# A graph network's edge stage: target rows by DMA for three chunks of four, and the table zeroed in stages

## The chip, the cores and the metric

The kernel runs on one core of a Trainium2 chip. The metric is the device time of one launch in microseconds. Five engines matter: TensorE (PE, its weight loads shown as PEld), VectorE (DVE), ScalarE (ACT), GpSimd (POOL) and SyncE (SP), which only issues DMAs here. ACT and POOL can issue DMAs too. The engines run their own instruction streams and meet through semaphores.

## What is computed

100,000 nodes of 128 features, 50,000 edges of 48 features, sorted by target node `dst`. The edges' features are summed per target; the nodes and these sums go through a network of three layers; its result is added to the node twice over and the rows are normalized.

```python
dst = minimum((100000 * uniform(50000) ** 2.0).astype(int32), 99999)   # then sorted
agg = segment_sum(edge_attr_48, dst, num_segments=100000)
h = silu(concatenate([x, agg], axis=1) @ W1 + b1)
h = silu(h @ W2 + b2)
out = layernorm(x + x + h @ W3 + b3)
```

As `dst` is the square of a uniform draw, few edges end at high nodes and many at low ones.

## The kernel before

**Tiles.** The edges form 400 tiles of 125 edges, and eight tiles are a chunk, so there are 50 chunks. The tiles run from high targets to low ones, permuted within blocks of 16. The nodes form 200 groups of 500, also from high to low. A table `node_sums` in device memory holds 48 sums per node.

**The edge stage** goes over the chunks. Within a tile, edges with the same target are summed by a matmul with a 125x125 matrix `match` that says which edges have equal targets. To make it, each partition needs its own edge's target (a column, `t_col`) and the targets of all 125 edges of each tile along the free axis (a row, the same on all partitions). PE makes the rows: ACT prepares `select` (`select_chunk`, L750), and two matmuls per chunk (`spread_half`, L559, recorded at L564) bring 4 x 125 targets each to all partitions of a PSUM bank. DVE compares row and column (`match_half`, L933, recorded at L936). PE then multiplies `match` by the edges' features (`sum_chunk`, L579, recorded at L588), ACT writes the sums back over the edges (`store_sums`, L757, recorded at L759), and marks a column of each chunk ahead of time (`set_firsts`, L743, recorded at L746). PE makes the spread of chunk c + 2 between the compare and the sum of chunk c (`spread_next`, L567). DVE does setup parts between chunks (`setup_part`, L958, by the table CHUNK_PARTS): ranges of the tiles (chunks 2 to 5), their rows (7, 8), the groups that each tile reaches (12 to 15), and what each group needs (18, 21). Once per four chunks it picks the rows to which sums go (`choose_spare`, `choose_rows`).

**SP** loads the edges four chunks at a time (`load_edges`, L310; `load_four`, L339), and behind each four issues two of the 30 DMAs that zero the table from a zeroed piece of SBUF (`zero_table`, L317). Each of these covers a 30th of every partition's share of the table.

**POOL** makes constants and per-tile flags, splits the weights, waits until the whole table is zero (`table_zeroed`, L491), and then adds the tiles' sums into the table, one indirect DMA for each of 400 tiles, at most four in flight (`scatter_chunk`, L498, recorded at L519). `tiles_landed` counts them.

**The node stage** goes over the groups in steps. SP loads x three groups ahead (L364) and the group's sums `agg_in` four groups ahead (L376), after a wait until the tiles that the group needs have landed (`tiles_needed`, L373); `agg_in` holds four groups, x eight. All loads and stores are issued by SP in one order: for step s the x of group s+3, the sums of group s+4, the store of group s-9. PE transposes the sums of two groups at a time (L722), one step ahead of the first of them, and runs the layers with split operands (L639 to L688). Before the first step ACT rounds x of two groups (`round_x`, L797) and stores the sums of the last two chunks.

Of the kernel before, what the change touches and what calls it, by code (L numbers as in the profile page):

```python
# [61 lines left out]
ZERO_PER_FOUR = 2  # L62
# [5 lines left out]
CHUNK_PARTS = {2: (0,), 3: (1,), 4: (2,), 5: (3,), 7: (4,), 8: (5,), 12: (6,), 13: (7,), 14: (8,), 15: (9,),  # L68
# [5 lines left out]
WARM_UP = 12  # L74
NORM_OPS = 16
# [48 lines left out]
def build_gnn(nc, xT, edge_rows, target_cols, target_rows, W1, b1, W2, b2, W3, b3, out):  # L124
# [9 lines left out]
    with ExitStack() as ctx:  # L134
# [7 lines left out]
        table = nc.dram_tensor("node_sums", (nodes + spare_rows, EDGE_DIM), F32, kind="Internal").ap()  # L142

# [27 lines left out]
        tile_min, tile_max = sb("tile_min", [chunks, CHUNK]), sb("tile_max", [chunks, CHUNK])  # L171
        conflict = sb("conflict", [1, tiles], I32)
# [15 lines left out]
        y_rows = sb("y_rows", [NODES_P, RING, NODES_J, NODE_DIM])  # L188
# [29 lines left out]
        halves = [slice(n * HALF * EDGE_TILE, (n + 1) * HALF * EDGE_TILE) for n in range(2)]  # L218
        min_row, max_row = within(x_flat, 0, 1, (tiles,)), within(x_flat, tiles, 1, (tiles,))
# [7 lines left out]
        to_spare = within(x_flat, RING * GROUP - tiles, EDGE_TILE, (tiles,))  # L227
        zeros = out_rows[:].rearrange("p g j c -> p (g j c)")
# [15 lines left out]
        zeros_made, table_zeroed = sem("zeros_made"), sem("table_zeroed")  # L244
# [14 lines left out]
        firsts_set, cols_ready = sem("firsts_set"), sem("cols_ready")  # L259
        summed, sums_stored = sem("summed"), sem("sums_stored")  # L260
# [21 lines left out]
        zero_dmas = ZERO_PARTS + 1  # L282
        assert zeros_n % (2 * ZERO_PARTS) == 0 and zero_cols >= spare_rows * EDGE_DIM // 128 and ZERO_PER_FOUR * (chunks // 4) <= ZERO_PARTS
# [21 lines left out]
        def _(sp):  # L305
# [9 lines left out]
            node_part = flat[0:nodes * EDGE_DIM].rearrange("(p z) -> p z", p=128)  # L315

            def zero_table(k):  # L317
                sp.dma_start(node_part[:, bass.ds(k * (2 * zero_cols), 2 * zero_cols)]
                             .rearrange("p (t z) -> p t z", t=2),
                             zeros[:, 0:zero_cols].rearrange("p (o z) -> p o z", o=1)  # L320
                             .to_broadcast([128, 2, zero_cols])).then_inc(table_zeroed, 16)
# [4 lines left out]
            for dst, src in ((w1x_raw[:], W1[0:NODE_DIM, :]),  # L326
# [10 lines left out]
                .then_inc(table_zeroed, 16)  # L337

            def load_four(i, zeros):  # L339
# [7 lines left out]
            with sp.Fori(1, chunks // 4) as i:  # L347
                load_four(i, ZERO_PER_FOUR)
# [3 lines left out]
            for k in range(ZERO_PER_FOUR * (chunks // 4 - 1), ZERO_PARTS):  # L352
                zero_table(k)
# [62 lines left out]
        def _(pool):  # L416
            nc.gpsimd.memset(ident[:], 0.0).then_inc(ident_made, 1)
            nc.gpsimd.memset(w1e_raw[:], 0.0).then_inc(w1e_cleared, 1)
# [54 lines left out]
            nc.gpsimd.tensor_tensor(below[:, 1, :], below[:, 0, :], above[:, 2, :], ALU.add).then_inc(pool_setup, 1)  # L473
            pool.wait_ge(pool_setup, 13)
# [16 lines left out]
            pool.wait_ge(table_zeroed, 16 * zero_dmas)  # L491
# [6 lines left out]
            def scatter_chunk(c, b, first=False):  # L498
# [8 lines left out]
                pool.wait_ge(copied_out, 2 * c + 2)  # L507
                for u in range(CHUNK):
# [43 lines left out]
        def _(pe):  # L552
# [6 lines left out]
            def spread_half(c, b, n):  # L559

                if n == 0:
                    pe.wait_ge(selected, c + 1)
# [4 lines left out]
            def spread_next(c, b):  # L567

                for n in range(2):
                    pe.wait_ge(matched, 2 * c + n + 1)  # L570
                    spread_half(c + 2, b, n)
# [20 lines left out]
            for c in range(2):  # L592
                for n in range(2):
# [4 lines left out]
                    spread_half(c, c, n)  # L598
            for c in range(2 + PART_CHUNKS):
                spread_next(c, c % 2)  # L600
# [141 lines left out]
        def _(act):  # L742
# [7 lines left out]
            def select_chunk(c, b):  # L750

                if not isinstance(c, int) or c > 1:
                    act.wait_ge(spread, 2 * c - 2)
# [27 lines left out]
            select_chunk(2, 0)  # L781
            for c in range(4):
                set_firsts(c + 2, (c + 2) % 4)
                select_chunk(c + 3, 1 - c % 2)
                store_sums(c, c % 2)
            with act.Fori(1, chunks // 4) as i:
                for k in range(4):
                    set_firsts(4 * i + k + 2, (k + 2) % 4)
                    select_chunk(4 * i + k + 3, 1 - k % 2)
                    store_sums(4 * i + k, k % 2)  # L790

# [109 lines left out]
        def _(dve):  # L901
# [31 lines left out]
            def match_half(c, b, n):  # L933

                dve.wait_ge(spread, 2 * c + n + 1)
                nc.vector.tensor_tensor(  # L936
                    match[b][:, n * HALF:(n + 1) * HALF, :],
                    t_row_ps[2 * b + n][0:EDGE_TILE, 0:HALF * EDGE_TILE].rearrange("p (u e) -> p u e", u=HALF),
                    t_col[:, bass.ds(c * CHUNK, CHUNK)][:, n * HALF:(n + 1) * HALF]
# [3 lines left out]
            def match_chunk(c, b, parts=(), chosen=None):  # L943
# [3 lines left out]
                match_half(c, b, 0)  # L947
                if chosen:
                    choose_spare(*chosen[:2])
                match_half(c, b, 1)  # L950
# [7 lines left out]
            def setup_part(k):  # L958
# [15 lines left out]
                elif k < 12:  # L974
                    h = k - 10
                    dve.wait_ge(reach_rowed, 1)
                    ins = nc.vector.tensor_reduce(need_col[:, h:h + 1], bank[6 + h][0:g_half, 0:chunks], AX_X, ALU.max)
                else:
# [5 lines left out]
            match_chunk(0, 0)  # L984
# [5 lines left out]
            match_chunk(1, 1)  # L990
# [5 lines left out]
            for c in range(2, unrolled):  # L996
                match_chunk(c, c % 2, CHUNK_PARTS.get(c, ()), chosen.get(c))
            with dve.Fori(unrolled // 4, chunks // 4) as i:
                for k in range(4):
                    match_chunk(4 * i + k, k % 2, chosen=(4 * i - CHOSEN, CHOSEN, i + (3 - unrolled // 4)) if k == 1 else None)  # L1000
            blocks = 2 + chunks // 4 - unrolled // 4
            match_chunk(chunks - 2, 0)
            match_chunk(chunks - 1, 1, chosen=(chunks - 2 - CHOSEN, CHOSEN, blocks + 1))
# [272 lines left out]
```

## Time and profile before

| | |
|---|---|
| median of 3 runs | 1539.64 us (1539.37 to 1540.18) |
| profiled execution | 1539.69 us, span 1537.90 us |
| PE busy | 1521.3 us, 99% |
| DVE busy | 1380.1 us, 90% |
| ACT busy | 1334.3 us, 87% |
| POOL busy | 941.2 us, 61% |
| edge stage, by PE's last sum matmul | to about 122 us |

Times of rows are from the start of the span. In the timeline a row gives start, duration, engine, line, operation, output and input tile and a count; what stands in brackets is the idle time before it and what ended it. DMA times to landing are from issue to completion.

### The profile page before, as it was taken

The page shows a single profiled execution, that of the slowest core. Times are in us where ns is not written, and L with a number is a line of the kernel's source. Part 1 is how long each engine was busy: PE and PEld are TensorE (multiplying, and loading weights), DVE is VectorE, ACT ScalarE, POOL GpSimd, SP SyncE. Part 2 cuts the span into 40 slices and gives each one's busy share as a digit, 9 for nine tenths or more (in the row PEclk, how much of TensorE's full clock was granted, in tenths as well). Part 3 has the DMA queues.
Part 4 walks back from the last instruction along what each step waited for, and adds up shares of the span by engine and source line. Part 5 has one row for each costly group of instructions (what it writes and reads, how often), then busy time and mean ns, then how long its engine had stood idle before and what let it go on. Part 6 is the DMA issues. An engine that isn't in the chain of part 4 may idle for free.

```text
span 1537.9 us, 34102 instructions
## 1 busy us (share of the span) xinstructions
PE 1521.3 (99%) x7768; PEld 1294.0 (84%) x7768; DVE 1380.1 (90%) x3583; ACT 1334.3 (87%) x2162; POOL 941.2 (61%) x567
## 2 busy tenths in 40 slices
PE   9999999999999999999999999999999999999996
PEld 8998888888888888888888888888888888888885
DVE  6666899999999999999999999999999999899997
ACT  3337899999999999999999999999999999999997
POOL 5337788778878877887887787878887400000003
PEclk9999999999999999999999999999999999999998
DMA  9964355555555545555554555555555433333332
GB/s 299 339 185 83 57 96 98 93 100 93 99 94 100 96 94 95 101 94 96 94 99 93 100 93 99 94 99 92 100 94 99 89 92 83 90 83 92 82 83 81
DMA packets 339212, 163.16 MB, mean 106 GB/s; under 512 B 273410, under 2 KB 306400, under 8 KB 339180
## 3 DMA queue, kind: packets, MB, share of 16 engines
q1 hardware_dynamic: 172780, 152.28, 36.8%
q0 software_dynamic: 166400, 10.51, 13.4%
q8 instruction: 14, 0.23, 0.1%
q14 instruction: 18, 0.15, 0.0%
HBM read 81.66 MB, written 80.19 MB: 105 GB/s over the span
## 4 chain that ended last, share of the span: by engine, by line
PE 98%; DVE 1%; ACT 0%; issue 0%; POOL 0%; DVEq 0%; ACTq 0%; POOLq 0%
PE bank L675 12%; PE bank L676 12%; PE bank L677 12%; PE l_both L647 6%; PE l_both L639 6%; PE l_both L648 6%; PE bank L660 6%; PE l_both L640 6%; PE bank L659 6%; PE l_both L641 6%; PE bank L661 6%; PE bank L688 6%; PE bank L588 5%; PE bank L722 3%; PE l_both L564 1%; PE bank L564 1%
## 5 line engine op out<-in xcount | busy, mean ns | idle before, releaser
L519 POOL DMA_INDIRECT node_sums<-sums_out,rows_out x400 | 846.5, 2116 | 219.6 <-issue 213.9
L1086 DVE TENSOR_TENSOR h_lo<-h,h_hi 128x500 fp32r<-128x500 f32 x400 | 269.6, 689 | 54.9 <-ACT h_hi L819 53.3
L675 PE MATMUL bank<-h_hi,w_hi 128*128 128x500 f32 x800 | 311.2, 389 | 0.0
L676 PE MATMUL bank<-h_lo,w_hi 128*128 128x500 f32 x800 | 311.2, 389 | 0.0
L677 PE MATMUL bank<-h_hi,w_lo 128*128 128x500 f32 x800 | 310.6, 388 | 0.0
L814 ACT ACTIVATE h<-bank,b_col 128x500 f32<-128x500 f32 x400 | 269.7, 674 | 39.2 <-PE bank L677 34.3
L1159 DVE TENSOR_TENSOR h_lo<-h,h_hi 128x1000 fp32r<-128x1000 f32 x200 | 241.1, 1206 | 26.9 <-ACT h_hi L860 22.3
L819 ACT ACTIVATE h_hi<-h 128x500 fp32r<-128x500 f32 x400 | 249.3, 623 | 17.9 <-ACT h L814 4.2
L851 ACT ACTIVATE h<-l_both 128x1000 f32<-128x1000 f32 x200 | 201.3, 1007 | 56.2 <-PE l_both L648 48.6
L860 ACT ACTIVATE h_hi<-h 128x1000 fp32r<-128x1000 f32 x200 | 207.2, 1036 | 2.6
L1130 DVE TENSOR_SCALAR out_rows<-y_rows,mean,rstd 125x128 f32<-125x128 f32 x573 | 203.3, 413 | 0.0
L1110 DVE BATCH_NORM_STATS2 stats<-y_rows 125x6 f32<-125x128 f32 x784 | 181.9, 280 | 0.0
L536 POOL TENSOR_SCALAR out_rows<-y_rows,mean,rstd 125x128 f32<-125x128 f32 x4 | 4.1, 1032 | 287.8 <-DMA out<-out_rows 287.8
L677 PEld LDWEIGHTS bank<-h_hi,w_lo 128*128 128x128 f32 x800 | 150.9, 189 | 31.0
L676 PEld LDWEIGHTS bank<-h_lo,w_hi 128*128 128x128 f32 x800 | 150.2, 188 | 30.5
L675 PEld LDWEIGHTS bank<-h_hi,w_hi 128*128 128x128 f32 x800 | 150.2, 188 | 30.4
L639 PE MATMUL l_both<-x_hi,w1x_hi 128*128 128x500 f32 x400 | 172.2, 431 | 0.3 <-ACT h L851 0.3
L659 PE MATMUL bank<-h_hi,w_hi 128*128 128x500 f32 x398 | 162.7, 409 | 0.0
L647 PE MATMUL l_both<-aggT,w1e_hi 112*128 112x500 f32 x400 | 157.0, 392 | 0.2 <-DVE aggT L1153 0.2
L648 PE MATMUL l_both<-aggT,w1e_lo 112*128 112x500 f32 x400 | 155.5, 389 | 0.0
L640 PE MATMUL l_both<-x_lo,w1x_hi 128*128 128x500 f32 x400 | 155.1, 388 | 0.0
L660 PE MATMUL bank<-h_lo,w_hi 128*128 128x500 f32 x398 | 154.9, 389 | 0.0
(126 smaller groups left out, 2871.5 us busy)
## 6 DMA issues: line engine op xcount, KB each, us to landing
x_in<-xT SPq DMA_DIRECT2D x200, 250.0 KB, 4.8
out<-out_rows SPq DMA_DIRECT2D x192, 250.0 KB
node_sums<-out_rows SPq DMA_DIRECT2D x30, 625.0 KB, 8.5
agg_in<-node_sums SPq DMA_DIRECT2D x200, 93.8 KB
edges<-edge_rows SPq DMA_DIRECT2D x50, 196.0 KB, 6.0
node_sums<-sums_out,rows_out POOLq DMA_INDIRECT x400, 4.7
out<-y_rows SPq DMA_DIRECT2D x8, 240.0 KB
yT<-target_rows SPq DMA_DIRECT2D x2, 195.3 KB
```

The costliest lines, as they stand in the source:

```text
L519: nc.gpsimd.indirect_dma_start(table, bass.IndirectOffsetOnAxis(ap=rows_out[:, b, u:u + 1], axis=0), sums_out[:, b, u, :], None, bounds_ch ...
L639: nc.tensor.matmul(o, w1x_hi[:, cols], x_hi[:, d, :], start=True, stop=False)
L640: nc.tensor.matmul(o, w1x_hi[:, cols], x_lo[:, d, :], start=False, stop=False)
L647: nc.tensor.matmul(o, w1e_hi[:, cols], aggT[:, d, :], start=False, stop=False)
L648: nc.tensor.matmul(o, w1e_lo[:, cols], aggT[:, d, :], start=False, stop=True).then_inc(l1_done, 1)
L659: nc.tensor.matmul(o, w3_hi[:, t, :], h2_hi[:, d, t, :], start=(t == 0), stop=False)
L675: nc.tensor.matmul(o, w2_hi[:, t, cols], h1_hi[:, d, t, :], start=(t == 0), stop=False)
L676: nc.tensor.matmul(o, w2_hi[:, t, cols], h1_lo[:, d, t, :], start=False, stop=False)
L677: last = nc.tensor.matmul(o, w2_lo[:, t, cols], h1_hi[:, d, t, :], start=False, stop=(t == HALVES - 1))
L814: nc.scalar.activation(h2[:, m, :], l2_ps[m][:, 0:GROUP], ACT.Silu, bias=b2_col[:, m:m + 1]).then_inc(h2_ready, 1)
L819: nc.scalar.activation(h2_hi[:, d, m, :], h2[:, m, :], ACT.Copy).then_inc(h2_hi_ready, 1)
L1086: nc.vector.tensor_tensor(h2_lo[:, d, m, :], h2[:, m, :], h2_hi[:, d, m, :].bitcast(F32), ALU.subtract).then_inc(h2_lo_ready, 1)
```

## The change

Three things change.

1. PE spreads, and ACT selects, only for chunks 0 to 3 and every fourth chunk after them (4, 8, ..., 48). The other 34 chunks compare with rows in SBUF: SP loads them with a DMA that reads a chunk's 1000 targets once for each of 128 partitions, into one of three slots (two in `y_rows`, made 128 partitions wide, and one in the upper part of `out_rows`; free in the edge stage). Such a load waits until the chunk four earlier has been compared. The compare is then between integers.
2. SP no longer zeroes the table behind the edge loads. At the start it zeroes the spare rows, the top three of 30 parts (nodes from 90,000, 20 groups), now contiguous parts of the table, and an extra piece `zero_part` in device memory, ahead of edges 4 to 7. The other 27 parts are zeroed by three DMAs of nine parts each, which ACT issues after its last chunk in the loop (47) and ahead of `round_x`; they copy `zero_part`, device memory to device memory.
3. POOL waits at the start for the top parts alone, and per chunk for those stages that its lowest target needs; DVE finds that target in a setup part at chunk 9, and POOL makes the wait's numbers in four operations. SP waits for all stages before it loads the sums of group 19.

```diff
+ROW_SLOTS = 3
+ZERO_STAGES = (3, 9, 9, 9)
 ...
+            def load_row(c, n):
+                sp.wait_ge(matched, 2 * c - 6)
+                sp.dma_start(rows_wide[n], target_rows[bass.ds(c, 1), :, :].rearrange("c u e -> c (u e)")
+                             .to_broadcast([128, CHUNK * EDGE_TILE])).then_inc(row_landed[n], 16)
 ...
+            zero_to(zero_part.rearrange("o z -> (o z)"), part_zeroed)
+            for k in range(*stage_parts[0]):
+                zero_to(flat[k * part_size:(k + 1) * part_size], top_zeroed)
+            with sp.Fori(1, chunks // 4) as i:
                 for k in range(4):
                     sp.wait_ge(edges_landed[k], 16 * i)
                     load_edges(4 * i + k, k)
-                for n in range(zeros):
-                    zero_table(ZERO_PER_FOUR * (i - 1) + n)
+                for k in range(1, 4):
+                    load_row(4 * i + k, k - 1)
 ...
+            load_row(chunks - 1, 0)
 ...
+                    if not s.in_loop and s.group(4) == 2 * RING + 3:
+                        for stage in range(1, len(ZERO_STAGES)):
+                            sp.wait_ge(stage_zeroed[stage], STAGE_DONE)
 ...
-            pool.wait_ge(table_zeroed, 16 * zero_dmas)
+            pool.wait_ge(zero_steps, len(ZERO_STAGES))
+            pool.wait_ge(top_zeroed, 16 * (1 + ZERO_STAGES[0]))
 ...
+                for stage, need in enumerate(needs, 1):
+                    pool.wait_ge(stage_zeroed[stage], need)
+                    pool.sem_inc(stages_seen, 1)
 ...
                 for k in range(4):
-                    spread_next(4 * i + k, k % 2)
+                    if k == 2:
+                        spread_next(4 * i + k, k % 2, i + 5)
                     sum_chunk(4 * i + k, k % 2)
 ...
+            act.wait_ge(part_zeroed, 16)
+            for stage in range(1, len(ZERO_STAGES)):
+                at, to = stage_parts[stage]
+                act.dma_start(flat_table[at * part_size:to * part_size].rearrange("(e t z) -> e t z", e=16, t=to - at),
+                              zero_part.rearrange("o (e z) -> e o z", e=16)
+                              .to_broadcast([16, to - at, part_size // 16])).then_inc(stage_zeroed[stage], 16)
 ...
+                if k == 0 or isinstance(i, int) and i == 0:
+                    dve.wait_ge(spread, 2 * c + n + 1 if isinstance(i, int) and i == 0 else 2 * i + n + 7)
+                    row, col = t_row_ps[2 * b + n][0:EDGE_TILE, 0:HALF * EDGE_TILE], t_col
+                else:
+                    if n == 0:
+                        dve.wait_ge(row_landed[k - 1], 16 * i)
+                    row, col = rows_wide[k - 1][0:EDGE_TILE, halves[n]], targets
```

## Rows read from the trace of the kernel before

**Rows 1.** The page, first part: busy time of each engine.
```profile
PE 1521.3 (99%) x7768; PEld 1294.0 (84%) x7768; DVE 1380.1 (90%) x3583; ACT 1334.3 (87%) x2162; POOL 941.2 (61%) x567
```
**Rows 2.** Chain of waits, 98 to 126 us: start, duration, what.
```profile
100.75 0.52 PE l_both L564 x2
101.26 1.68 PE bank L588 x16
...
116.66 5.21 PE bank L588 x48
```
**Rows 3.** DMA view, 30 to 60 us: packets, then issues with us to landing.
```profile
DMA packets 5430, 10.15 MB, mean 338 GB/s; under 512 B 463, under 2 KB 2932, under 8 KB 5427
...
node_sums<-out_rows SPq DMA_DIRECT2D x8, 625.0 KB, 8.6
edges<-edge_rows SPq DMA_DIRECT2D x20, 196.0 KB, 6.2
```
**Rows 4.** DMA view, 92 to 122 us.
```profile
x_in<-xT SPq DMA_DIRECT2D x2, 250.0 KB, 3.1
```
**Rows 5.** Timeline, DVE, 100 to 130 us.
```profile
101.02 0.68 DVE L936 TENSOR_TENSOR h<-bank,x_in 125x500 f32<-125x500 f32 x1 [0.94 <-PE bank L588]
...
102.55 0.18 DVE L930 TENSOR_TENSOR scatter_rows<-go_spare,targets 125x32 f32 x1
...
105.42 1.26 DVE L936 TENSOR_TENSOR h<-bank,x_in 125x500 f32<-125x500 f32 x2 [0.94 <-PE bank L588]
...
128.30 0.68 DVE L1008 TENSOR_TENSOR x_lo<-x_in,x_hi 128x500 fp32r<-128x500 f32 x1
```
**Rows 6.** Groups of DVE, 8 to 94 us: count, busy us, mean ns, idle before.
```profile
L972 DVE TENSOR_REDUCE reach_max<-y_rows 50x50 f32<-50x400 f32 x4 | 3.5, 864 | 0.0
L962 DVE TENSOR_REDUCE tile_min<-yT 50x4 f32<-50x500 int32 x2 | 1.3, 656 | 0.0
...
L966 DVE COPY x_in<-bank 1x400 f32<-1x400 f32 x2 | 1.1, 556 | 0.2 <-PE bank L608 0.2
```
**Rows 7.** Timeline: two DMA issues of SP; POOL's first step after its table wait.
```profile
21.34 1.00 SPq L318 DMA_DIRECT2D node_sums<-out_rows  x2
...
97.78 0.50 POOL L502 COPY sums_out<-edges 125x384 f32<-125x384 f32 x1 [46.26 <-issue]
```
**Rows 8.** Timeline, ACT, end of the edge stage.
```profile
118.86 1.12 ACT L797 ACTIVATE x_hi<-x_in 128x500 fp32r<-128x500 f32 x2
...
121.89 0.50 ACT L759 ACTIVATE edges<-bank 125x392 f32<-125x392 f32 x1 [1.27 <-PE bank L588]
```
**Rows 9.** DMA view: 62.6-63.7, 63.7-64.8 (two), 64.8-65.9; last 34.2-35.5 us.
```profile
q1 hardware_dynamic: 242, 0.45, 106.7%
...
q1 hardware_dynamic: 186, 0.40, 95.7%
q8 instruction: 1, 0.02, 6.2%
...
q1 hardware_dynamic: 180, 0.42, 104.9%
...
DMA packets 128, 0.29 MB, mean 220 GB/s; under 512 B 6, under 2 KB 42, under 8 KB 127
```
**Rows 10.** DMA view, 19.5 to 20.5 us, zeroing alone: packets, MB, share.
```profile
q1 hardware_dynamic: 164, 0.39, 102.1%
```
**Rows 11.** DMA view, 105.9 to 106.3 us, a load of agg alone.
```profile
q1 hardware_dynamic: 130, 0.02, 30.2%
```
**Rows 12.** Timeline, SP's issues at the start of the node stage.
```profile
121.48 0.86 SPq L376 DMA_DIRECT2D agg_in<-node_sums  x1
122.40 0.91 SPq L364 DMA_DIRECT2D x_in<-xT  x1
```
**Rows 13.** Timeline, PE: transposes of the sums of groups 2 and 3, 4 and 5.
```profile
128.58 0.59 PE L722 MATMUL bank<-ident,agg_in 125*128 125x125 f32 x4
...
140.33 0.59 PE L722 MATMUL bank<-ident,agg_in 125*128 125x125 f32 x4
```

More of the change, by code:

```diff
@@ L74 @@
 WARM_UP = 12
+ROW_SLOTS = 3
+ZERO_STAGES = (3, 9, 9, 9)
+STAGE_DONE = 17
 NORM_OPS = 16
@@ L171, in build_gnn @@
         tile_min, tile_max = sb("tile_min", [chunks, CHUNK]), sb("tile_max", [chunks, CHUNK])
+        chunk_min, zero_flag = sb("chunk_min", [1, chunks]), sb("zero_flag", [1, len(ZERO_STAGES) - 1, chunks])
+        zero_need = sb("zero_need", [1, len(ZERO_STAGES) - 1, chunks], I32)
         conflict = sb("conflict", [1, tiles], I32)
@@ L218, in build_gnn @@
         halves = [slice(n * HALF * EDGE_TILE, (n + 1) * HALF * EDGE_TILE) for n in range(2)]
+        wide_flat, out_flat = y_wide[:].rearrange("p g j c -> p (g j c)"), out_rows[:].rearrange("p g j c -> p (g j c)")
+        row_len = CHUNK * EDGE_TILE
+        rows_wide = [within(wide_flat, 0, 128, (row_len,)), within(wide_flat, row_len, 128, (row_len,)),
+                     within(out_flat, OUT_RING * NODES_J * NODE_DIM - row_len, 128, (row_len,))]
+        rows_wide = [r.bitcast(I32) for r in rows_wide]
+        assert OUT_RING * NODES_J * NODE_DIM - row_len >= zero_cols
         min_row, max_row = within(x_flat, 0, 1, (tiles,)), within(x_flat, tiles, 1, (tiles,))
@@ L227, in build_gnn @@
         to_spare = within(x_flat, RING * GROUP - tiles, EDGE_TILE, (tiles,))
+        flat_table = table.rearrange("n c -> (n c)")
         zeros = out_rows[:].rearrange("p g j c -> p (g j c)")
@@ L259, in build_gnn @@
         firsts_set, cols_ready = sem("firsts_set"), sem("cols_ready")
+        row_landed = [sem(f"row_landed{n}") for n in range(ROW_SLOTS)]
+        stage_zeroed = [sem(f"stage_zeroed{n}") for n in range(len(ZERO_STAGES))]
+        top_zeroed, part_zeroed, chunk_mins, zero_steps = (
+            sem("top_zeroed"), sem("part_zeroed"), sem("chunk_mins"), sem("zero_steps"))
+        stages_seen = sem("stages_seen")
         summed, sums_stored = sem("summed"), sem("sums_stored")
@@ L280, in build_gnn @@
         last_stored, act_scaled = sem("last_stored"), sem("act_scaled")
-        zero_dmas = ZERO_PARTS + 1
-        assert zeros_n % (2 * ZERO_PARTS) == 0 and zero_cols >= spare_rows * EDGE_DIM // 128 and ZERO_PER_FOUR * (chunks // 4) <= ZERO_PARTS
+        assert zeros_n % (2 * ZERO_PARTS) == 0 and zero_cols >= spare_rows * EDGE_DIM // 128 and sum(ZERO_STAGES) == ZERO_PARTS
+        stage_parts = [(ZERO_PARTS - sum(ZERO_STAGES[:n + 1]), ZERO_PARTS - sum(ZERO_STAGES[:n]))
+                       for n in range(len(ZERO_STAGES))]
+        stage_top = [to * nodes // ZERO_PARTS for at, to in stage_parts]
+        top_groups = (nodes - stage_top[1]) // GROUP
+        assert all(to * nodes % ZERO_PARTS == 0 for at, to in stage_parts) and top_groups >= 2 * RING + 4
         front = [Step(0, s, groups) for s in range(-4, 2 * RING)]
@@ L351, in _ @@
                 load_edges(chunks - 2 + k, k)
-            for k in range(ZERO_PER_FOUR * (chunks // 4 - 1), ZERO_PARTS):
-                zero_table(k)
+            load_row(chunks - 1, 0)
             def step(s):
@@ L417, in _ @@
             nc.gpsimd.memset(ident[:], 0.0).then_inc(ident_made, 1)
+            for stage in range(1, len(ZERO_STAGES)):
+                pool.sem_inc(stage_zeroed[stage], 1)
             nc.gpsimd.memset(w1e_raw[:], 0.0).then_inc(w1e_cleared, 1)
@@ L473, in _ @@
             nc.gpsimd.tensor_tensor(below[:, 1, :], below[:, 0, :], above[:, 2, :], ALU.add).then_inc(pool_setup, 1)
+            pool.wait_ge(chunk_mins, 1)
+            for stage in range(1, len(ZERO_STAGES)):
+                nc.gpsimd.tensor_scalar(zero_flag[:, stage - 1, :], chunk_min[:], float(stage_top[stage]), STAGE_DONE - 1.0,
+                                        ALU.is_lt, ALU.mult).then_inc(zero_steps, 1)
+            pool.wait_ge(zero_steps, len(ZERO_STAGES) - 1)
+            nc.gpsimd.tensor_scalar(zero_need[:], zero_flag[:], 1.0, None, ALU.add).then_inc(zero_steps, 1)
             pool.wait_ge(pool_setup, 13)
@@ L507, in scatter_chunk @@
                 pool.wait_ge(copied_out, 2 * c + 2)
+                needs = [pool.value_load(zero_need[0:1, stage - 1, bass.ds(c, 1)], min_val=1, max_val=STAGE_DONE)
+                         for stage in range(1, len(ZERO_STAGES))]
+                for stage, need in enumerate(needs, 1):
+                    pool.wait_ge(stage_zeroed[stage], need)
+                    pool.sem_inc(stages_seen, 1)
                 for u in range(CHUNK):
@@ L597, in _ @@
                         pe.wait_ge(top_rounded, 1)
-                    spread_half(c, c, n)
+                    spread_half(c, c, n, c + 1)
             for c in range(2 + PART_CHUNKS):
-                spread_next(c, c % 2)
+                if c < 2 or c % 4 == 2:
+                    spread_next(c, c % 2, c + 3 if c < 2 else 5 + c // 4)
                 sum_chunk(c, c % 2)
@@ L748, in set_firsts, with select_chunk @@
                     .then_inc(firsts_set, 1)
-            def select_chunk(c, b):
+            def select_chunk(c, b, spreads=0):
                 if not isinstance(c, int) or c > 1:
-                    act.wait_ge(spread, 2 * c - 2)
+                    act.wait_ge(spread, spreads)
                 nc.scalar.activation(select[:, b, :], pick[:, bass.ds(c, 1)].to_broadcast([128, EDGE_TILE]),
@@ L780, in _ @@
             set_firsts(1, 1)
-            select_chunk(2, 0)
+            select_chunk(2, 0, spreads=2)
             for c in range(4):
                 set_firsts(c + 2, (c + 2) % 4)
-                select_chunk(c + 3, 1 - c % 2)
+                if c < 2:
+                    select_chunk(c + 3, 1 - c, spreads=4 + 2 * c)
                 store_sums(c, c % 2)
@@ L788, in _ @@
                     set_firsts(4 * i + k + 2, (k + 2) % 4)
-                    select_chunk(4 * i + k + 3, 1 - k % 2)
+                    if k == 1:
+                        select_chunk(4 * i + 4, 0, spreads=2 * i + 8)
                     store_sums(4 * i + k, k % 2)
+            act.wait_ge(part_zeroed, 16)
+            for stage in range(1, len(ZERO_STAGES)):
+                at, to = stage_parts[stage]
+                act.dma_start(flat_table[at * part_size:to * part_size].rearrange("(e t z) -> e t z", e=16, t=to - at),
+                              zero_part.rearrange("o (e z) -> e o z", e=16)
+                              .to_broadcast([16, to - at, part_size // 16])).then_inc(stage_zeroed[stage], 16)
             def round_x(s):
@@ L996, in _ @@
             for c in range(2, unrolled):
-                match_chunk(c, c % 2, CHUNK_PARTS.get(c, ()), chosen.get(c))
+                match_chunk(c // 4, c % 4, c % 2, CHUNK_PARTS.get(c, ()), chosen.get(c))
             with dve.Fori(unrolled // 4, chunks // 4) as i:
                 for k in range(4):
-                    match_chunk(4 * i + k, k % 2, chosen=(4 * i - CHOSEN, CHOSEN, i + (3 - unrolled // 4)) if k == 1 else None)
+                    match_chunk(i, k, k % 2, chosen=(4 * i - CHOSEN, CHOSEN, i + (3 - unrolled // 4)) if k == 1 else None)
             blocks = 2 + chunks // 4 - unrolled // 4
-            match_chunk(chunks - 2, 0)
-            match_chunk(chunks - 1, 1, chosen=(chunks - 2 - CHOSEN, CHOSEN, blocks + 1))
+            match_chunk(chunks // 4, 0, 0)
+            match_chunk(chunks // 4, 1, 1, chosen=(chunks - 2 - CHOSEN, CHOSEN, blocks + 1))
             def x_rest(s):
```

56 lines of the change are left out of this document (29 added, 27 removed).

## The prediction

> **What bounds the kernel now.** The page's first part is read first: PE is busy in 99% of the span [rows 1]. That says only that the bound must be looked for on PE, stage by stage. The chain of waits around the end of the edge stage comes next: it stays on PE, and each chunk is two pieces, 1.68 us of the eight sum matmuls (L588) and 0.52 us of the two spreads (L564) that bring the target rows of a later chunk into PSUM, 2.20 us together; the last three chunks have no spread and stand as one piece of 5.21 us. At 116.66 + 5.21 = 121.87 us the last sum ends, called T here, and the node stage follows [rows 2]. In it PE is limited by its own matmuls, so what the edge stage gains or what holds up the first groups arrives at the end undiminished. The DMA view of the edge stage shows the second limit: 338 GB/s, with one zeroing DMA landing 8.6 us and one edge load 6.2 us after issue [rows 3], while a 250 KB load of x on a quiet queue lands in 3.1 us [rows 4]. All hardware queues are full until the table is zero.
>
> **Own time.** The profiled execution took 1539.69 us with a span of 1537.90, so 1.79 us lie around the span; the median of the runs is 1539.64. The sum is made against 1539.7.
>
> **The spreads (removed).** Chunks 5 to 7, 9 to 11, up to 45 to 47, and 49 lose their spread: 11 x 3 + 1 = 34 pieces of 0.52 us [rows 2], 17.7 us of PE's path if nothing else is late. A block of four chunks would go from 4 x 2.20 = 8.80 to 4 x 1.68 + 0.52 = 7.24 us. The 34 selects that go from ACT were hidden behind PE and are worth nothing.
>
> **DVE, late next.** Two compares take 1.26 us back to back, and DVE waits 0.94 us for PE's sum [rows 5]. That cover shrinks to 0.42 us. Chunks with extra work need more: a quarter of the reach maximum is 0.86 us, a tile range 0.66, a row copy 0.56 [rows 6]; the new minimum at chunk 9 is bounded by 0 and 0.86 and taken at 0.56, the other one-partition operation. With 0.1 us of handover a chunk with the reach part takes 2.2 us, so three of the spared spreads (13 to 15) are lost, 1.6 us; chunks 5, 7, 9 and 21 lose 0.2 to 0.4 each, 1.2 us. Choosing rows stretches one compare pair per block to 102.73 - 101.02 = 1.71 us [rows 5], 0.1 us over with the handover. Together 3 us. The compare itself reads SBUF instead of PSUM; the x remainder, which reads SBUF, costs 0.68 us for the same 500 columns against 0.68 for a compare [rows 5], so nothing changes there.
>
> **The row loads (added).** Each is 128 x 4000 B = 0.512 MB, three per block with four edge loads of 0.201 MB: 2.34 MB. At 338 GB/s [rows 3] that is 6.9 us, under 7.24 us but close. The other bound is a loop: a slot's load waits for the compare four chunks earlier, then comes the issue (0.5 us [rows 7]), the landing and the next compare pair (1.35). With the landing of x plus 0.25 MB more, 3.1 + 0.7 = 3.8 us, that is 5.7 us and free; with the 6.2 us of a full queue it is 8.1, and with 8.6 us it is 10.5 us per block. I take 7.5 us, nearer the free end, as the queue is no longer full of zeros: 0.25 x 11 = 3 us lost; the bounds are 0 and, from 10.5, some 36 us. Behind the waiting row load in SP's order stand the next four edge loads; they are issued five chunks ahead and tolerate it.
>
> **Start.** SP now issues four zeroing DMAs (2.56 MB, 7.6 us at that rate) ahead of edges 4 to 7, where it had only the spare rows. ACT's marks for chunk 4 and, behind them on ACT, the store of chunk 2 wait for that landing; it falls at about 17 to 18 us, when PE sums chunk 3. I take 2 us, bounds 0 and 7.6.
>
> **POOL.** Four small operations (1 us) come before the weight split; the stage waits hold POOL's scatters from chunk 2 on. The scatter of the first 16 tiles starts earlier than its 97.78 us [rows 7] and lies beside the edge stage; by the draw of dst in the reference those 16 tiles serve the first 15 groups, so POOL's wait is not the first to be felt. Nothing is taken.
>
> **End of the edge stage.** ACT issues the three stage DMAs after the store of chunk 47, ahead of the two x roundings (1.12 us) and the last stores. At 0.5 to 0.9 us each [rows 7, 12] this is 1.5 to 2.7 us, of which ACT's 1.27 us of idle time [rows 8] covers part: 1 us lost, bounds 0 and 2. So the edge stage gives 17.7 - 3 - 3 - 2 - 1 = 9 us (8.7).
>
> **The stage DMAs (moved into the node stage).** 27 of 30 parts, 17.3 MB, used to lie under PE's sums; now they start at about T - 1, DRAM to DRAM, as three DMAs of 16 rows with nine runs of 40,000 B in each: 27 runs per engine if one row goes to one engine. What does such a run do to the loads beside it? Where the saturated hardware queue meets one 16 KB instruction packet, that packet takes 6.2% of the 16 engines over 1.1 us, one engine (6.25%) for all of it, and the share of q1 falls from 106.7% to 95.7% and is back at 104.9% after it [rows 9]: the queue's packets on that engine stood still rather than shared it. By the price of the zeroing packets (164 in 1 us at 102.1%, 100 ns for 2.4 to 2.5 KB [rows 10]) 40,000 B are 1.6 us; by the instruction packet (1.1 us for 16 KB) 2.6 us. So the stages need 44 to 70 us. I take 50, nearer the zeroing packets, which have the same target, plus what gets in between.
>
> In that time the loads of the node stage pass a few at a time. The load of agg is 500 runs of 192 B, and uses 30% of the engines [rows 11], five, so 100 runs on each; with one run let through per stage run, only 27 of them pass in the whole time. The loads of x and agg for groups 0 to 3 are issued before the stages start (SP needs some 1.8 us per group [rows 12]); agg 4 waits for the first transpose, about T, and so comes in behind. PE needs groups 4 and 5 at their transpose, 140.33 - 121.87 = 18.5 us after T [rows 13]. The stages end near T - 1 + 50, then agg 4, x 4 and agg 5 take some 5 us: T + 54. PE stalls for 54 - 18.5 = about 36 us; with 44 us of stages 30, with 70 us 56, and with group 3 missed too some 12 more (the transpose of 2 and 3 is due 6.7 us after T). If runs do share an engine finely, the stall is 0. Who stands behind: PE's layers 2 and 3 of the groups in hand, then everything.
>
> The Trainium skill speaks against the change here: by "DMA: Bandwidth & Descriptors", section "Queues, rings and completion order", each DMA engine goes round its queues and drains a whole packet of one before it takes the next. By that rule the stall comes, and the sum is the forecast; by a fine sharing of bytes it would be the first rival. The row on the instruction packet agrees with the rule.
>
> **Sum.** 1539.7 - 9 + 36 = 1567 us. In this case alone: 1550 to 1590.
>
> **Rivals.** (1) *The stages pass beside the loads.* For it: the page shows no case of 40,000 B runs, and only five of 16 engines carry agg. Against: the instruction packet. Then the gain of the edge stage stands: 1539.7 - 9 = 1531, from 1523 to 1537. It decides once agg 4 and 5 land within 18.5 us of T. (2) *The row loads become the bound.* The 128 copies read the same 4000 B, which nothing in the trace does; the slowest stretch of a full queue moved 220 GB/s [rows 9]. 2.34 MB at that rate are 10.6 us per block, 1.8 over today's 8.80: 11 x 1.8 = 20 us later, less the other terms, about 1556, without any stall in the node stage. It decides above 8.80 us per block. (3) *The gain is hidden anyway*: landings of about 6.2 us make the block 8.1 us, which gives 7 us back, and start, DVE and end take them: 1539, without a stall.
>
> **How the numbers follow.** Stall 0.42, rival 1 0.38, rival 2 0.10, rival 3 0.10. The measurement tells about 0.2% (3 us) from no change. Faster 0.39 (rival 1 and a little of 3), same 0.08 (most of rival 3), slower 0.53 (stall, rival 2, the rest). Cases of both signs hold most of the chance, so the range goes from rival 1 to the stall with 70% of its sizes: 1525 to 1586, and leaves out 2 in 10.
>
> **What would show it.** In the chain of waits of the changed kernel the 0.52 us piece should stand once per four chunks, and blocks should last 7.2 to 8.1 us; compares that wait for the row DMA would show rival 2 or 3. T should be near 113 us. After T the transpose L722 should wait for agg, by 30 us or more in one or two pieces, while packets over 8 KB fill the DMA view; if L722 never waits, the forecast is wrong in its largest term and the time is near 1531. If the transposes wait for POOL's scattered tiles instead, the place of the stall is right and its cause is not.

## The result: 1598.6 us, and the profile after

The changed kernel took 1598.55 us (median of 4 runs, 1597.75 to 1599.83) against 1539.76 us of the kernel before on the same chip: ratio 1.0385, 95% interval 1.0372 to 1.0398, some 59 us slower. The forecast of 1567 us had the direction, but the time lies above its range (1525 to 1586).

The page of the changed kernel, its first part, the DMA queues, the group of ACT's x rounding, and the DMA issues (us to landing last):

```profile
span 1598.0 us, 34628 instructions
PE 1522.8 (95%) x7700; PEld 1295.6 (81%) x7700; DVE 1389.9 (87%) x3584; ACT 1327.8 (83%) x2127; POOL 957.0 (60%) x571
...
q10 hardware_dynamic: 480, 17.28, 3.2%
...
L856 ACT ACTIVATE x_hi<-x_in 128x500 fp32r<-128x500 f32 x200 | 122.3, 612 | 50.6 <-DMA x_in<-xT 48.3
...
node_sums<-zero_part ACTq DMA_DIRECT2D x3, 5625.0 KB, 38.2
y_wide<-target_rows SPq DMA_DIRECT2D x23, 500.0 KB, 4.6
```

PE is as busy in microseconds as in [rows 1], but idle for 75 us of the span instead of 17. q10 is new: the three stage DMAs in a queue of ACT's, 480 packets. ACT idles 48.3 us before one x_in. Two stretches hold the loss.

**The edge stage got longer, not shorter.** The chain of waits at its end (start, duration, what), to be laid beside [rows 2]:

```profile
100.15 0.52 PE l_both L611 x2
100.66 3.43 PE bank L635 x32
104.09 0.13 issue
104.22 1.94 PE bank L635 x16
...
108.23 0.51 PE l_both L611 x2
```

The spread is there once in four chunks, as the change says, and a block lasts 108.23 - 100.15 = 8.08 us against 8.80. Yet the stage ends later. When the sums of some chunks end, read from the trace's matmuls (us from the span's start; the last column is T):

```
chunk            3     5    10    12    22    35    47    49
before        18.8  23.1  35.8  40.2  63.3  91.9 118.3 121.9
after         17.7  30.5  51.6  55.1  77.8 104.1 128.3 131.9
```

By chunk 10 the kernel is 15.8 us behind; then it gains some 0.6 us per block, and ends 10.0 us late. The timeline and the windows (PE, PEld, DVE, ACT, POOL busy us with counts, PEclk, DMA share, GB/s) of that start:

```profile
8.48 3.23 SPq L345 DMA_DIRECT2D node_sums<-out_rows  x3
...
12.12 3.75 SPq L338 DMA_DIRECT2D edges<-edge_rows  x4
...
22.55 0.22 ACT L795 ACTIVATE edges<-first_bits 125x8 f32<-125x8 f32 x1 [8.23 <-DMA edges<-edge_rows]
...
23.29 7.22 PE L635 MATMUL bank<-edges,h 125*125 125x98 f32 x32 [5.56 <-ACT edges L795]
```
```profile
20.00:30.00 10.00, 6.65 (x31) 6.52 (x31) 3.02 (x5) 2.13 (x8) 2.38 (x2) 0.52 0.95 342
30.00:40.00 10.00, 10.00 (x65) 9.56 (x65) 3.57 (x6) 1.20 (x4) 10.00 (x10) 0.50 0.55 187
40.00:50.00 10.00, 10.00 (x48) 9.82 (x47) 7.21 (x7) 2.07 (x7) 9.92 (x9) 0.50 0.33 104
50.00:60.00 10.00, 9.38 (x78) 9.03 (x77) 8.88 (x13) 2.66 (x9) 9.42 (x7) 0.94 0.68 219
```

SP issues the early zeroing DMAs up to 11.7 us and only then edges 4 to 7, whose landing ACT's marks (L795) await, so PE waits 5.56 us, from 17.7 to 23.3 us. Within that wait the granted clock falls to 0.50, TensorE's level of 1.2 GHz, and stays there to about 51 us; the 32 sums of two chunks take 7.22 us where the chain above has 3.43.

**The stop in the node stage.** SP's and ACT's issues and PE's first instruction after the stop, from the timeline (start, duration):

```profile
123.39 1.02 SPq L409 DMA_DIRECT2D agg_in<-node_sums  x1
...
126.36 0.88 SPq L409 DMA_DIRECT2D agg_in<-node_sums  x1
...
128.62 2.61 ACTq L847 DMA_DIRECT2D node_sums<-zero_part  x3
...
129.07 0.86 SPq L409 DMA_DIRECT2D agg_in<-node_sums  x1
129.98 50.45 SPq L394 DMA_DIRECT2D x_in<-xT  x1
...
187.72 1.07 PE L771 MATMUL bank<-ident,agg_in 125*128 125x125 f32 x4 [48.29 <-issue]
```

PE stops from 139.4 to 187.7 us at the transpose of the sums of groups 2 and 3 (L771, L722 in [rows 13]). SP's next issue, a load of x, stands for 50.45 us; that its queue was full is inferred, as no row names it. The DMA view of 140 to 160 us and of 160 to 180 us (packets, MB, share) shows why:

```profile
q10 hardware_dynamic: 181, 6.60, 100.1%
q1 hardware_dynamic: 55, 0.01, 0.3%
...
q10 hardware_dynamic: 182, 6.64, 98.4%
q0 software_dynamic: 182, 0.01, 1.4%
q1 hardware_dynamic: 56, 0.01, 0.5%
```

Of the 181 packets of q10, 165 are runs of 40,000 B (6.60 MB) and 16 are semaphore writes of 4 B. Each of 16 engines so moves 165 / 16 = 10.3 runs in 20 us, 1.94 us each. The load of agg lies on some five engines ([rows 11]: 30.2% of 16), which let 55 / 5 = 11 of its packets pass, spread over the whole window; POOL's queue q0 passes 182 beside 182 of q10. The queues take turns, about one packet each, whatever its size: 100 packets of 192 B per engine wait behind a large one every time. This agrees with the rule that the prediction cites from the Trainium skill, "DMA: Bandwidth & Descriptors", section "Queues, rings and completion order".

Together: 10.0 us at T and 48.3 us of stop are 58.3 of the 60.1 us between the spans. The other 1.8 us fit the clock: up to 191.1 us it is at the 1.2 GHz level, and PE's first matmuls after the stop take 0.61 to 0.77 us instead of 0.39.

### The profile page after: what moved, and what is told of

Read it like the earlier page. It is cut to its first block, busy times and chain, and to the rows that moved or that the text cites. A ratio compares the mean times of both kernels' runs of the same rounds, so it can differ in the third digit from the quotient of the medians.

```text
span 1598.0 us, 34628 instructions
## 1 busy us (share of the span) xinstructions
PE 1522.8 (95%) x7700; PEld 1295.6 (81%) x7700; DVE 1389.9 (87%) x3584; ACT 1327.8 (83%) x2127; POOL 957.0 (60%) x571
## 4 chain that ended last, share of the span: by engine, by line
PE 92%; another core or an unknown queue 3%; DVE 1%; DMA 1%; SPq 1%; issue 1%; ACT 0%; ACTq 0%; DVEq 0%
PE bank L726 11%; PE bank L724 11%; PE bank L725 11%; PE l_both L696 6%; PE l_both L688 6%; PE l_both L690 6%; PE l_both L697 6%; PE bank L708 6%; PE bank L710 6%; PE l_both L689 6%; PE bank L709 6%; PE bank L737 5%; PE bank L635 5%; PE bank L771 3%; DMA y_wide<-target_rows 1%
## 5 line engine op out<-in xcount | busy, mean ns | idle before, releaser
L725 PE MATMUL bank<-h_lo,w_hi 128*128 128x500 f32 x800 | 310.1, 388 | 0.0
L1202 DVE TENSOR_SCALAR out_rows<-y_wide,mean,rstd 125x128 f32<-125x128 f32 x573 | 197.9, 408 | 0.0
L1182 DVE BATCH_NORM_STATS2 stats<-y_wide 125x6 f32<-125x128 f32 x784 | 182.1, 281 | 0.0
L1080 DVE TENSOR_TENSOR x_lo<-x_in,x_hi 128x500 fp32r<-128x500 f32 x200 | 135.9, 680 | 49.7 <-ACT x_hi L856 49.7
L725 PEld LDWEIGHTS bank<-h_lo,w_hi 128*128 128x128 f32 x800 | 150.5, 188 | 31.6
L856 ACT ACTIVATE x_hi<-x_in 128x500 fp32r<-128x500 f32 x200 | 122.3, 612 | 50.6 <-DMA x_in<-xT 48.3
L690 PE MATMUL l_both<-x_hi,w1x_lo 128*128 128x500 f32 x400 | 155.6, 389 | 0.0
```

The costliest lines, as they stand in the source:

```text
L690: nc.tensor.matmul(o, w1x_lo[:, cols], x_hi[:, d, :], start=False, stop=False)
L725: nc.tensor.matmul(o, w2_hi[:, t, cols], h1_lo[:, d, t, :], start=False, stop=False)
```

## The experiments

The kernel before took 1544.1 us beside the first four runs, 1543.4 beside the next four and 1543.3 beside the last two. Versions f, i, k and l were run 10, 9, 5 and 5 times, the others once. Where chunks end in each (us; rows of the two kernels are above). The expectations read T from another zero, 0.2 to 0.3 us higher: their 119.9 and 125.7 are the 119.5 and 125.5 here.

```
chunk            3     5    10    12    22    35    47    49
b_runs_4000   17.6  30.8  46.4  50.5  83.5 109.6 134.0 137.5
c_start       18.4  21.9  33.2  36.7  65.5  91.5 115.8 119.5
d_awake       18.1  29.5  40.7  44.2  75.8 101.8 126.1 129.6
e_rows_alone  18.1  25.6  41.0  45.1  77.9 110.8 144.5 148.0
f_start_steps 17.8  21.3  32.6  36.1  66.2  97.8 122.0 125.5
g_pool_late   18.2  21.7  33.0  36.5  58.0  89.5 113.8 117.3
h_four        18.4  21.9  33.2  36.7  65.3  91.4 115.7 119.2
i_both        17.3  20.8  32.1  35.6  57.6  93.7 118.0 121.5
k_mixed       17.7  21.2  32.5  36.9  60.1  86.1 110.4 113.9
l_mixed_four  17.8  21.2  32.5  36.9  60.1  85.3 107.7 111.2
```

**b_runs_4000: the stage DMAs in runs of a tenth of the size.**

```diff
-  flat_table[...].rearrange("(e t z) -> e t z", e=16, t=to - at)
+  flat_table[...].rearrange("(e t z) -> e t z", e=16, z=1000)
 ...
```

> The changed kernel with its three stage DMAs cut into runs of 4,000 B in place of 40,000 B (270 runs per engine in place of 27, the same 17.3 MB). Theory (each engine takes one packet of each queue in turn, whatever its size; in the changed kernel's trace 55 of SP's packets pass in 20 us beside 181 stage packets, which is one for one on the five engines that carry agg): 100 runs of agg then pass beside 100 small stage runs, some 17 us, so the stall of 48 us before the second transpose falls to between 5 and 20 us and the time to 1555 to 1575. Rival (17.3 MB simply fill the engines, whatever their runs): the stall stays near 45 us and the time near 1597. Second rival (a whole DMA's share of an engine is one packet): as the first. The edge stage is the same in each, its last sum near 131.9 us.

1600.9 us, 56.8 above the kernel before beside it, where the changed kernel was 58.8 above: hardly a gain. PE's waits in the node stage, ACT's issues, and the queues from 140 to 160 us:

```profile
PE l_both L688 <- DVE x_lo L1080: 23.9, 1, 23.9
PE bank L771 <- issue: 17.8, 1, 17.8
```
```profile
134.23 26.17 ACTq L847 DMA_DIRECT2D node_sums<-zero_part  x3
```
```profile
q10 hardware_dynamic: 1539, 6.09, 86.4%
q1 hardware_dynamic: 587, 0.39, 8.1%
```

Turns of one packet hold here too. q1's 587 packets are 398 of 192 B (agg, 80 on each of five engines), 159 of 2,000 B (x, 10 on each of 16) and 30 semaphore writes, so some 92 to 96 lie on each of the five, beside 1539 / 16 = 96 of q10. Ten times as many packets of loads pass.

The stop is 41.7 us in two pieces, of different kinds. The 17.8 us at the transpose of groups 4 and 5 are a wait for agg, within the 5 to 20 us of the theory: SP gets about one group through in 20 us where PE wants one in 7. The 23.9 us before it are not: ACT's own issue of the three DMAs stands for 26.17 us (2.61 in the changed kernel), and `round_x`, for which DVE and PE wait, comes behind it on ACT. The expectation priced the turns and left out the engine that issues. T is later too (137.5), by 5.7 us at chunk 22 already and so not by this edit: the same edge stage can differ by that much between two traces.

**c_start: the early zeroing DMAs go behind blocks 1 to 5** of edges and rows, so edges 4 to 7 are issued first.

```diff
+  load_block(1)
 ...
   sp.dma_start(flat[nodes * EDGE_DIM:]...)          # spare rows
   for k in range(*stage_parts[0]):
+      load_block(2 + k - stage_parts[0][0])
       zero_to(flat[k * part_size:(k + 1) * part_size], top_zeroed)
+  load_block(5)
+  zero_to(zero_part...)
 ...
```

> The changed kernel with the early zeroing DMAs moved behind the loads of edges and rows, one per block of four chunks (blocks 1 to 5); the stage DMAs are untouched. Theory (edges 4 to 7 and row 5 wait behind 2.6 MB of zeros, PE stands still, and its clock is granted at half from 20 to 50 us): no stop at chunk 4, the granted clock stays at 1.0, the last sum ends at 112 to 118 us in place of 131.9, and with the stall of some 48 us left the time is 1580 to 1586. Rival (the row loads themselves are what is slow at the start): chunk 5 still waits for its row by 5 us or more and the last sum ends after 125 us, the time stays above 1590.

1588.1 us, 44.0 above before; T = 119.5, later than the 112 to 118 expected. Chunks 4 to 9 take 1.75 us each but for the 3.83 at chunk 6, as before, and by chunk 12 the kernel is 3.5 us ahead. The stop of 49.4 us is untouched. But between chunks 12 and 22 it takes 28.8 us against 23.2, which neither theory held. DVE and POOL in that stretch, by the timeline:

```profile
44.53 6.86 DVE L1008 TENSOR_TENSOR h<-y_wide,targets 125x500 f32<-125x500 int32 x4
...
58.03 2.04 DVE L987 SCALAR_TENSOR_TENSOR go_spare<-edges,first_over,x_in 125x128 f32<-125x128 f32 x1
...
44.46 3.25 POOL L510 TENSOR_SCALAR x_in<-x_in 1x1200 f32<-1x1200 f32 x1
```

Four compares of 0.67 us take 6.86 us while POOL makes its conflict flags. That the compare is now between integers is not the reason: the choice of rows at 58.03, all f32 in SBUF, takes 2.04 us beside POOL's weight split. In the kernel before, where POOL idles then, the same instruction takes 0.43 us:

```profile
56.82 0.43 DVE L922 SCALAR_TENSOR_TENSOR go_spare<-edges,first_over,x_in 125x128 f32<-125x128 f32 x1
```

That led to g and k.

**d_awake: matmuls of the identity before chunks 4 and 5**, 26 and 8 of them, fill PE's wait; the late edges stay.

> The changed kernel with 26 matmuls of the identity (into a bank that is not in use) ahead of the wait for chunk 4's sum and 8 ahead of chunk 5's, so that PE works where it stood still; all waits on DMAs stay. Theory (of the 15.6 us lost by chunk 10, some 6 to 7 are the wait and the rest is the clock at half that follows it): the granted clock stays at 1.0 from 20 to 50 us, the last sum ends 7 to 10 us earlier, at 122 to 125 us, and the time is 1588 to 1592. Rival (PE is held up by data there, and the clock only shows it): nothing changes, 1597 to 1600.

1599.0 us, 54.9 above before; T = 129.6 against the 122 to 125 expected, so a miss in total. The window of 20 to 30 us:

```profile
20.00:30.00 10.00, 9.96 (x98) 9.74 (x97) 3.51 (x6) 2.50 (x9) 1.85 (x1) 1.00 0.95 343
```

The clock stays at 1.00 and chunk 10 ends at 40.7 instead of 51.6: 10.9 us of the late start were the clock, and the remaining 4.9 above before the late edges themselves. From chunk 10 to 22 the kernel then takes 35.0 us against 27.6 of before, in the same stretch as c_start.

**e_rows_alone: rows from DMA, but the whole table zeroed in the edge stage by SP**, two parts per four chunks, no stages.

> The row loads alone: the changed kernel with the whole table zeroed by SP in the edge stage, two DMAs behind each four edge loads and eight at its end, as before; no stage DMAs, and POOL waits for all of it. Theory (the rows fit the queue only because the zeros are gone): 46 MB in the edge stage at about 340 GB/s are 135 us, blocks take 9.5 to 11.5 us, the last sum ends at 130 to 150 us, no stall of tens of us in the node stage unless POOL's late start holds up the first groups; 1555 to 1585. Rival (rows are cheap, only the moved zeroing costs): blocks stay near 8.1 us and the time is below 1540.

1606.6 us, above the expected range; T = 148.0. The DMA view from 70 to 130 us:

```profile
q1 hardware_dynamic: 8714, 19.82, 103.4%
...
y_wide<-target_rows SPq DMA_DIRECT2D x12, 500.0 KB, 9.1
```

Edges, rows and zeros of a block are 2.34 + 1.28 = 3.62 MB, which at the 331 GB/s of this stretch need 10.9 us; rows land after 9.1 us. So rows and early zeros don't go together: here rival 2 is real. PE then waits 29.5 us for agg, because POOL starts to scatter only at 158.33, when the last zeros have landed.

**f_start_steps: c_start with the stages' 27 parts issued by SP**, two in each of the first 14 node steps, in runs of 4,000 B.

```diff
+  if not s.in_loop and s.ring_no == 0 and 0 <= s.off < 2 * RING:
+      for stage, k in later[2 * (s.off - 0):2 * (s.off - 0 + 1)]:
+          zero_later(stage, k)                      # sp.dma_start
 ...
-  act.dma_start(...)                                # the three stage DMAs
```

> c_start again, but the 27 parts of the stages are issued one by one by SyncE, two in each of the first 14 steps of the node stage, in runs of 4,000 B, instead of three at once by ScalarE ahead of the first steps. Theory (what stops the first steps is that 17.28 MB wait in a second queue that takes turns with the loads, packet for packet): with little standing in a second queue at a time the 49 us stop of c_start is gone, no idle time of TensorE there is over 10 us, the edge stage ends at 119 to 121 as in c_start, and the time is 1537 to 1550. Rival (the stages' bytes themselves have to be paid, in and out of the 16 DMA engines, wherever they are issued): the 38 us that they took come back as waits in the first 14 steps, 1560 to 1585.

1538.8 us against 1543.4: ratio 0.9970, interval 0.9957 to 0.9983. PE's largest wait from 118 to 260 us is now

```profile
PE l_both L704 <- ACT h L920: 0.3, 1, 0.3
```

The same 17.3 MB are zeroed in the same stage, with x landing in 7.3 us, and PE waits for none of it: the bytes were not the price. From T to the end of the span f takes 1415.4 us, the kernel before 1416.1. Smaller runs alone don't do it (b); which of the spacing and SP's own queue does wasn't tried apart. T = 125.5 missed the 119 to 121, in a profiled execution of 1542.7 us where the median is 1538.8: from chunk 12 to 26 the held compares stop PE, and its clock falls to 0.73 over 50 to 75 us.

**g_pool_late: c_start, with POOL's flags and weight split begun only after the compares of chunk 24.**

```diff
   pool.wait_ge(dve_setup, ROWS_DONE)
+  pool.wait_ge(matched, 48)
```

> c_start again, but GpSimd begins its flags and the split of the weights only after the compares of chunk 24, some 30 us later. Theory (a compare with both operands in SBUF is held for as long as a GpSimd instruction that reads SBUF runs, and the other way round): chunks 13 to 22 lose their long compares (steps of 1.75 to 2.4 us, 17 and 20 as before the change), chunk 22 ends 4 us or more earlier than in c_start, at 61 to 62; compares of over 1.2 us then show at chunks 24 to 38, where GpSimd works now, and cost part of it again: the edge stage ends at 115 to 119.9. Rival (the compares are long there because their row lands late, or is written meanwhile, or because of VectorE's other reductions): long compares and the 6 us step of chunk 17 stay where they are, and the edge stage ends at 119.9.

1586.2 us. The slow stretch moved with POOL. Chunk 22 ends at 58.0 instead of 65.5, 5.3 us ahead of before; from chunk 24 to 36 the kernel loses again, and T = 117.3. DVE and POOL just after chunk 24's compares:

```profile
63.59 2.09 DVE L1009 TENSOR_TENSOR h<-y_wide,targets 125x500 f32<-125x500 int32 x2
65.61 2.91 DVE L1009 TENSOR_TENSOR h<-out_rows,targets 125x500 f32<-125x500 int32 x2
68.44 1.25 DVE L1009 TENSOR_TENSOR h<-l_both,x_in 125x500 f32<-125x500 f32 x2
...
63.70 4.28 POOL L508 TENSOR_TENSOR x_in<-x_in 1x399 f32<-1x399 f32 x3
68.07 3.56 POOL L511 TENSOR_SCALAR x_in<-x_in 1x1200 f32<-1x1200 f32 x1
```

Compares whose rows lie in y_wide or out_rows are stretched; the pair that reads l_both, in PSUM, takes its 1.25 us beside a POOL instruction of 3.56 us.

**h_four: f with four compare buffers from chunk 24 on.**

> f_start_steps again, but from chunk 24 on the compares write to four buffers in turn instead of two, so that VectorE may be two chunks further ahead of TensorE. Theory (the 2.07 us of a chunk without a spread are compare plus handover, since a compare can't start before the sum two chunks earlier is done): a block of four chunks falls from 8.1 to 7.4 us, the edge stage ends 3 to 4 us earlier than in f_start_steps, at 116, and the time is 3 to 4 us shorter. Rival (VectorE itself, or SyncE's loads of rows, need 8.1 us for a block): blocks stay at 8.1 and the time stays.

1537.4 us, within the 1536.6 to 1542.7 of f's runs, and not by the theory: a block stays at 8.09 us. T = 119.2 is that of c (119.5), whose code up to chunk 24 is the same; f's trace lost more there. The second compare of a block now waits for its row, and in its middle for the choice of rows, which needs a stored sum:

```profile
98.56 0.68 DVE L1014 TENSOR_TENSOR h<-y_wide,targets 125x500 f32<-125x500 int32 x1 [1.30 <-DMA y_wide<-target_rows]
100.47 0.27 DVE L992 SCALAR_TENSOR_TENSOR go_spare<-edges,first_over,x_in 125x32 f32 x1 [1.23 <-ACT edges L825]
```

**i_both: h with g's delay.**

> f_start_steps with the four buffers of h_four and the late GpSimd of g_pool_late. If both theories hold, the edge stage ends at 111 to 116 and the time is 4 to 9 us below f_start_steps, so 0 to 0.6% below the kernel before. If GpSimd's late work costs the late compares what it cost the early ones, the edge stage ends no earlier than in h_four.

1539.4 us, ratio 0.9974 (0.9956 to 0.9993), T = 121.5, both short of what the two theories promised: POOL's late work meets rows from chunk 24 on (5.3 us for chunk 29, 5.7 for 33), so moving it gains nothing over f.

**k_mixed: f, with chunks 12 to 23 fed by spreads as in the kernel before.**

```diff
+  by_spread = [c for c in range(chunks) if c < 4 or 12 <= c < 24 or c % 4 == 0]
 ...
-  if k == 0 or isinstance(i, int) and i == 0:       # row from PSUM
+  if k == 0 or isinstance(i, int) and c in turn:    # turn: place of c in by_spread
```

> f_start_steps again, but chunks 12 to 23, beside which GpSimd makes its flags and splits the weights, take their rows from TensorE's spreads as in the kernel before, so that their compares read one operand from PSUM; no row of these chunks is loaded. Theory (only compares with both operands in SBUF are held by GpSimd): no compare of chunks 12 to 23 takes over 0.75 us, these chunks take the 2.2 us (17 and 20: 2.8) of before, some 27 us in all instead of the 33 of f_start_steps, TensorE's clock stays whole, and the edge stage ends at 113 to 117 instead of 125.7; the time is 5 to 10 us below the kernel before (0.3 to 0.65%). Rival (GpSimd holds VectorE whatever the compare reads, the kernel before escaping it only by its other timing): long compares stay in chunks 13 to 22 and the edge stage ends at 120 or later.

1531.7 us, ratio 0.9925 (0.9912 to 0.9939), T = 113.9 as expected; the 11.6 us gained on before are a little more than the 5 to 10 expected. Compares (ns min/median/max) of c_start, then of k_mixed:

```profile
L1008 DVE TENSOR_TENSOR h<-y_wide,targets x46: 655/678/3403, 18.5 to 116.9; 125x500 f32<-125x500 int32 x46
...
L1008 DVE TENSOR_TENSOR h<-bank,x_in x4: 666/673/678, 10.6 to 15.1; 125x500 f32<-125x500 f32 x4
```
```profile
L1016 DVE TENSOR_TENSOR h<-y_wide,targets x34: 660/674/681, 17.8 to 111.3; 125x500 f32<-125x500 int32 x34
L1016 DVE TENSOR_TENSOR h<-bank,x_in x16: 660/674/679, 9.7 to 58.5; 125x500 f32<-125x500 f32 x16
```

**l_mixed_four: k with what held h's block removed**: four buffers, a block's rows issued before the next block's edges, the choice after the last compare.

```diff
-  chosen=(4 * i - CHOSEN, CHOSEN, ...) if k == 1 else None
+  chosen=(4 * i - CHOSEN, CHOSEN, ...) if k == 3 else None
```

> k_mixed, and from chunk 24 on what holds the 8.1 us block of four in turn: four buffers for the compares (as in h_four), the three rows of a block issued before the edges of the next, and the choice of target rows, which waits for a stored sum, made after the block's last compare and not inside its second. Theory (in h_four the block stayed at 8.1 us because the second compare waited for its row, 1.3 us at 98.56, and for that choice, 1.23 us at 100.47): blocks fall to 7.4 to 7.6 us, the edge stage ends 3 to 4 us earlier than in k_mixed, at 109 to 113, and the time is 3 to 4 us shorter than k_mixed's. Rival (three row slots with a landing of 5 us hold the block): it stays at 8 us and nothing is gained on k_mixed.

1528.2 us against 1543.3: ratio 0.9900 (0.9886 to 0.9914), the best version, 1% below the kernel before. The chain now has no wait between sums:

```profile
96.28 0.52 PE l_both L641 x2
96.80 6.92 PE bank L665 x64
103.72 0.52 PE l_both L641 x2
```

A block is 7.44 us, T = 111.2; from T to the end it takes 1415.5 us, so the whole gain lies in the edge stage. Its three edits were not tried one by one.

## Why the prediction was wrong where it was

- **Spreads removed: right.** One 0.52 us piece per four chunks; l's block of 7.44 us is what the sum promised (7.24, where a chunk's sums are 1.73 and not 1.68).
- **Stage DMAs: the mechanism was right, the stop was mis-sized.** 1.94 us per run and 432 / 165 x 20 = 52 us for all 432 runs stand against 1.85 and 50. What failed is the step "the loads of x and agg for groups 0 to 3 are issued before the stages start": SP needed 2.7 to 3.0 us per group, not 1.8, and agg 2 left at 129.07, 0.45 us after ACT began. So the stop was 48.3 us and not 36; the case "with group 3 missed too some 12 more" came, 36 + 12 = 48. f shows that the same bytes, in the same stage, need not cost it. The 1.8 was a misreading of [rows 12]: it adds the durations of two issues (0.86 + 0.91). The kernel before, too, issues its loads of agg 2.7 to 2.9 us apart, at 121.48 us and then

```profile
124.15 0.85 SPq L376 DMA_DIRECT2D agg_in<-node_sums  x1
...
127.09 0.86 SPq L376 DMA_DIRECT2D agg_in<-node_sums  x1
```

- **Start: mis-sized, and its consequence was missing.** Of 2 us (0 to 7.6) came a 5.6 us wait of PE, inside the bounds; then the half clock, 10.9 us by d, which had no term. At chunk 10 the kernel was 15.8 us behind.
- **DVE: a wrong step.** "The compare itself reads SBUF instead of PSUM ... so nothing changes there" rested on an x remainder of 0.68 us [rows 5], from a stretch in which POOL only issued scatters. Beside POOL instructions that read SBUF a compare took up to 3.40 us; in c_start that cost 5.6 us between chunks 12 and 22. g moves it, k removes it.
- **Block: within the bounds, and another cause.** 8.08 us where 7.5 was taken. Rows landed in 4.6 us, in time; with two buffers a compare waits for the sum two chunks before, and 1.94 + 0.13 us take the place of 1.75. Four buffers alone did not shorten it (h), as two other waits then held it; l removed all three together.
- **POOL's scatters and the end of the edge stage: right.** PE waited for no scatter that the trace names; ACT's issues cost 2.3 us of ACT's idle time and 0.4 us of PE's wait, under the 1 us taken.
- **Rivals.** Rival 1 is what f, k and l show, once the stages don't fill a second queue. Rival 2 came only with the zeros kept (e). Rival 3's block of 8.1 us came, but by the compare buffers and not by landings of 6.2 us, and beside a stall. In the changed kernel none of them decided.

So the edge stage gave -10.0 us instead of 9, and the stop took 48.3 instead of 36: 19.0 + 12.3 of the 31.6 us between 1567 and 1598.55. The direction was right by the stop, as forecast; the sign of the edge stage's term was wrong.

## What to carry to other kernels

A bulk DMA that is moved "out of the way" into another queue took turns here, packet for packet, with every load beside it; count the packets of the loads on their engines, not bytes, and look also at what the issuing engine has to do next. Feeding the bulk in small, spaced pieces through the queue that orders the loads cost nothing (f). Before an operand is moved from PSUM to SBUF, look which POOL instructions read SBUF in the same stretch, and take its price from such a stretch. A short wait of PE early in a dense stage has to be priced with the clock that follows it.

## What was not expected of the hardware

- VectorE and GpSimd held each other: a compare with both operands in SBUF took up to 3.40 us instead of 0.68 beside a POOL instruction of 3.25 us (c), and one with an operand in PSUM 0.66 to 0.68 in every run; a TENSOR_TENSOR of POOL's flags on 1x397 took 2.15 us in c, and 1.02 in the kernel before. The Trainium skill, "SBUF — State Buffer", section "Who interferes with whom", states this rule for VectorE instructions with two SBUF inputs against GpSimd instructions that read SBUF; the traces of g and k agree. Drawn on before the prediction, it would have given the slow chunks a term.
- A wait of 5.56 us on PE was followed by some 30 us at the 1.2 GHz level, although PE was busy for all of 30 to 50 us; with matmuls in the wait the clock stayed at 2.4 GHz.
- One issue on SP stood for 50.45 us while another engine's queue drained, and with ten times as many runs ACT's own issue of that queue's DMAs stood for 26.17 us (b).
